# The second norm's root moved from GpSimd to ScalarE and VectorE, and expert weights formed from a signed logit gap

## What was changed

GpSimd no longer raises the variance to a power; ScalarE takes a square root into `devB` and VectorE its reciprocal into `rstdB`. The scatters on GpSimd are split 3, 3 and 2 instead of 3, 2 and 3, and the later two groups wait for the fourth and the seventh high part of the next chunk. ScalarE's Exp of the gap is gone; a row carries the gap itself with a sign, and in the third stage ScalarE forms the logistic function of it for each tile, 128 partitions by up to 4 values, before VectorE multiplies. Sizes of small tiles and names of semaphores that go with it are left out here.

```diff
@@ -827,11 +829,6 @@
                 pool.dma_start(sorted_dram[row:row + TT, :].rearrange("(p r) w -> p r w", p=P),
                                spare_rows[:, k]).then_inc(spares_in, 16)
 
-            def root2(c, q):
-
-                pool_waits((var2_kept, c + 1), (trow_kept, 2 * c - 2), (mask_kept, c - 1))
-                nc.gpsimd.tensor_tensor(rstdB[:, q], varB[:], power[:], ALU.pow).then_inc(rstd2_kept, 1)
-
             def scatter(c, q, first, last, *after):
 
                 pool_waits(*(after if first else ((trow_kept, 2 * c + 2), (posi_kept, c + 1))))
@@ -849,10 +846,8 @@
                 after_first = not isinstance(c, int) or c > 0
                 if after_first:
                     scatter(c - 1, 1 - q, 0, 3)
-                root2(c, q)
-                if after_first:
-                    scatter(c - 1, 1 - q, 3, 5, (rstd2_kept, c + 1))
-                    scatter(c - 1, 1 - q, 5, 2 * RT, turned(AC))
+                    scatter(c - 1, 1 - q, 3, 6, turned(4))
+                    scatter(c - 1, 1 - q, 6, 2 * RT, turned(7))
                 if isinstance(c, int) and c < SPARE:
                     lay_spare(c)
                 if isinstance(c, int) and c == NE:
@@ -1023,9 +1018,17 @@
                 dst = h1tok[:, c * RT:(c + 1) * RT] if isinstance(c, int) else h1tok[:, bass.ds(c * RT, RT)]
                 A(dst.rearrange("p (a b) d -> p a b d", a=2), hl_ps[:, :, :, 0:D], ACT.Copy).then_inc(res_kept, 1)
 
-            def keep_gapexp(c):
-                at_least(act, gap_kept, c + 1)
-                A(top[:, 3], top[:, 2], ACT.Exp).then_inc(gapexp_kept, 1)
+            def keep_dev2(c):
+                at_least(act, var2_kept, c + 1)
+                at_least(act, rstd2_kept, c)
+                A(devB[:], varB[:], ACT.Sqrt).then_inc(dev2_kept, 1)
+
+            def keep_gate(m, i, q):
+                b = (q - 1) % XRING
+                at_least(act, tile_in[b], 16 * ((m // XRING if isinstance(m, int) else i - int(q == 0)) + 1))
+                at_least(act, ytok_kept, m - 1)
+                k = rows_of_tile(m)
+                A(gate[:, b % 2, 0:k], tin[:, b, 0:k, D + 1], ACT.Sigmoid).then_inc(gate_kept, 1)
 
             def keep_x(n, q):
                 at_least(act, xt_done, n + 1)
@@ -1046,8 +1049,6 @@
                 for j in range(AC):
                     if more:
                         keep_aTh(c + 1, j)
-                    if j == 0 and (not isinstance(c, int) or c > 0):
-                        keep_gapexp(c - 1)
                     if not more and j == 0:
                         keep_x(0, 0)
                     if j == 1:
@@ -1057,13 +1058,13 @@
                         keep_squares(c, q, j - 2)
                         if not more:
                             keep_hid(0, j - 2)
+                    if j == 4:
+                        keep_dev2(c)
                     if j == AC - 1:
                         keep_trow(c, q, 0)
                         if not more:
                             keep_hid(0, 2)
                         keep_trow(c, q, 1)
-                        if not more:
-                            keep_gapexp(c)
                     if isinstance(c, int) and 1 <= c <= NE and j == 0:
                         act.wait_ge(ws_2[c - 1], 16)
                         A(w2split[:, c - 1, :, 0], w2raw[:, c - 1, :, 1], ACT.Copy).then_inc(high_kept, 1)
@@ -1092,6 +1093,7 @@
                 if is_tile(n - 1):
                     e = act.value_load(whosei[0:1, n - 1:n] if isinstance(n, int) else whosei[0:1, bass.ds(n - 1, 1)],
                                        min_val=0, max_val=NE - 1)
+                    keep_gate(n - 1, i, q)
                 if is_tile(n) and not first:
                     keep_hid(n, 1)
                 if is_tile(n - 1):
@@ -1274,6 +1276,11 @@
                 at_least(dve, rstd2_kept, c)
                 V.tensor_scalar(varB[:], varB[:], EPS, None, ALU.add).then_inc(var2_kept, 1)
 
+            def keep_rstd2(c, q):
+                at_least(dve, dev2_kept, c + 1)
+                at_least(dve, trow_kept, 2 * c - 2)
+                V.reciprocal(rstdB[:, q], devB[:]).then_inc(rstd2_kept, 1)
+
             step_no = [0]
             wide = lambda a: a.unsqueeze(2).to_broadcast([P, RT, NE])
 
@@ -1331,21 +1338,16 @@
 
             def weigh(c, q):
 
-                at_least(dve, gapexp_kept, c + 1)
+                at_least(dve, gap_kept, c + 1)
                 at_least(dve, scattered[q], 16 * 2 * RT * (c // 2) if isinstance(c, int) else 8 * 2 * RT * (c - q))
                 dve.wait_ge(goal_kept, SETUP)
-                both = [P, 2, RT]
                 mine = trow[:, q, :, :, D:D + 1].bitcast(I32)
-                step_no[0] += 2
-                V.tensor_tensor(top[:, 10], top[:, 4], top[:, 5], ALU.is_gt).then_inc(route, 1)
-                V.tensor_tensor(top[:, 11], top[:, 5], top[:, 4], ALU.is_gt).then_inc(route, 1)
-                link(c, V.tensor_scalar(top[:, 6], top[:, 3], 1.0, None, ALU.add))
-                step_no[0] += 1
-                V.reciprocal(top[:, 7], top[:, 6]).then_inc(route, 1)
+                gaps = trow[:, q, :, :, D + 1:D + 2].rearrange("p k r o -> p k (r o)")
+                link(c, V.tensor_tensor(top[:, 10], top[:, 4], top[:, 5], ALU.is_gt))
                 V.tensor_scalar(mine, mine, 2 * CT, None, ALU.add)
-                link(c, V.tensor_tensor(top[:, 8:10], top[:, 10:12], top[:, 3].unsqueeze(1).to_broadcast(both), ALU.max))
-                V.tensor_tensor(trow[:, q, :, :, D + 1:D + 2].rearrange("p k r o -> p k (r o)"), top[:, 8:10],
-                                top[:, 7].unsqueeze(1).to_broadcast(both), ALU.mult)
+                link(c, V.tensor_scalar(top[:, 11], top[:, 10], -2.0, 1.0, ALU.mult, ALU.add))
+                V.tensor_tensor(gaps[:, 0], top[:, 11], top[:, 2], ALU.mult)
+                V.scalar_tensor_tensor(gaps[:, 1], top[:, 11], -1.0, top[:, 2], ALU.mult, ALU.mult)
 
             def rows_of(c, q):
 
@@ -1431,6 +1433,7 @@
                     if j == 5:
                         if not more:
                             low_hid(0, 0)
+                        keep_rstd2(c, q)
                         take_logits(c, q)
                         largest(c, 0)
                     if not more and j == 6:
@@ -1544,13 +1547,14 @@
 
             def weigh_y(m, b):
                 at_least(dve, yt_done, m + 1)
+                at_least(dve, gate_kept, m + 1)
                 if isinstance(m, int):
                     at_least(dve, y_out[b % 2], results_sent(m - 2))
                 else:
                     dve.wait_ge(y_out[b % 2], 8 * TR * (m - b % 2) - SHORT * (1 - b % 2))
                 k = rows_of_tile(m)
                 V.tensor_tensor(ytok[:, b % 2, 0:k], yt_ps[:, 0:k * D].rearrange("p (r d) -> p r d", r=k),
-                                tin[:, b, 0:k, D + 1:D + 2].to_broadcast([P, k, D]), ALU.mult).then_inc(ytok_kept, 1)
+                                gate[:, b % 2, 0:k].unsqueeze(2).to_broadcast([P, k, D]), ALU.mult).then_inc(ytok_kept, 1)
 
             def tile(n, i, q):
                 if is_tile(n) and not (isinstance(n, int) and n == 0):
```

More of the change, by code:

```diff
@@ L189, in build @@
         power = sb("power", [P, GB])
+        gate = sb("gate", [P, 2, TR])
         rank = sb("rank", [P, RT, NE])
@@ L264, in build @@
         square = sb("square", [P, RT, D], stack=second)
-        sb("behind_tiles", [P, 1072], stack=second)
+        sb("behind_tiles", [P, 1068], stack=second)
         lgraw = sb("lgraw", [P, RT, NE + 1], stack=second)
@@ L268, in build @@
         varB = sb("varB", [P, RT], stack=second)
+        devB = sb("devB", [P, RT], stack=second)
         rstdB = sb("rstdB", [P, 2, RT], stack=second)
@@ L366, in build @@
             "aT_done", "aTh_kept", "aTl_kept", "proj_done", "h1_kept"))
[L367 to L370, removed]
+        wrc_done, wrc_kept, lean_kept, square_kept, var2_kept, dev2_kept, rstd2_kept, shift_kept = (sem(n) for n in (
+            "wrc_done", "wrc_kept", "lean_kept", "square_kept", "var2_kept", "dev2_kept", "rstd2_kept", "shift_kept"))
+        route, mask_kept, gap_kept, gate_kept, count_done, posi_kept = (sem(n) for n in (
+            "route", "mask_kept", "gap_kept", "gate_kept", "count_done", "posi_kept"))
         trow_kept, res_done, res_kept, goal_kept = (sem(n) for n in (
@@ L394, in build @@
         Z_THEN = {1: 4, 2: 6, 6: 10}
-        NR = 25
+        NR = 22
         block = ctx.enter_context(nc.Block())
```

## What the kernel has to compute

```python
h = _L0_tok_ref(x, W, b)                        # x (128, 750, 32) -> h (128, 92, 128)
h = h + _L0_attn_ref(_layernorm(h), Wq, Wk, Wv, Wlt)
h = h + _L0_ffn_ref(_layernorm(h), Wr, br, W1, b1, W2, b2)

def _layernorm(x, eps=1e-05):
    m, v = mean(x), var(x)                      # over the last axis
    return (x - m) / sqrt(v + eps)

def _L0_ffn_ref(x, Wr, br, W1, b1, W2, b2):     # 8 experts, K = 2
    gates = softmax(t @ Wr + br)
    top_vals, top_idx = top_k(gates, 2)
    top_vals = top_vals / top_vals.sum(-1)
    combine = einsum('tk,tke->te', top_vals, one_hot(top_idx, 8))
    for e in range(8):
        out = out + combine[:, e:e+1] * (relu(t @ W1[e] + b1[e]) @ W2[e] + b2[e])
```

## The kernel as it stood

| what | value |
|---|---|
| time, median of 3 runs | 1499.92 us |
| the profiled execution, time and span | 1500.72 us, 1498.9 us |
| busy: PE, DVE, ACT, POOL | 1399.7, 1184.3, 1008.2, 788.0 us |
| a stretch of the second stage, 856.0 to 868.7 us: PE, DVE, ACT, POOL busy | 11.44, 10.23, 9.01, 9.72 us |
| the third stage, 1110 to 1400 us: PE, DVE, ACT, POOL busy | 275.28, 187.52, 151.44, 175.59 us |
| granted TensorE clock, mean | 0.979 |
| chain that ended last: PE, DVE, POOL, issue | 70%, 11%, 7%, 7% |

### Its profile

The page is one execution under the profiler, slowest core; times in us unless marked ns, Lnnn a source line. Parts: engine busy times, 40 slices in busy tenths (PEclk is TensorE's granted clock), DMA queues, the critical chain, the costliest instruction groups (busy, mean ns, idle before and its releaser), DMA issues.

```text
span 1498.9 us, 32061 instructions
## 1 busy us (share of the span) xinstructions
PE 1399.7 (93%) x7812; PEld 1121.1 (75%) x7812; DVE 1184.3 (79%) x3231; ACT 1008.2 (67%) x2311; POOL 788.0 (53%) x888
## 2 busy tenths in 40 slices
PE   5899999999999999999998988898987999999993
PEld 4677888888888888888886766666765888888871
DVE  2988898989899898989897688777777766666655
ACT  2677887878887888878786666666654555555540
POOL 1675444444444444444442477767666565665561
PEclk8999999999999999999999999999999999999997
DMA  3422222222222222222224988777755787777779
GB/s 85 154 76 73 88 100 76 91 80 87 87 80 91 76 91 80 101 80 91 79 78 144 297 273 273 219 233 227 223 172 198 279 292 254 249 251 246 243 284 362
DMA packets 180725, 245.76 MB, mean 164 GB/s; under 512 B 32641, under 2 KB 143761, under 8 KB 180657
## 3 DMA queue, kind: packets, MB, share of 16 engines
q1 hardware_dynamic: 159872, 206.57, 41.5%
q0 software_dynamic: 13920, 31.33, 6.4%
q10 hardware_dynamic: 6864, 7.09, 1.4%
HBM read 99.85 MB, written 89.51 MB: 126 GB/s over the span
## 4 chain that ended last, share of the span: by engine, by line
PE 70%; DVE 11%; POOL 7%; issue 7%; DMA 2%; ACT 2%; SPq 1%; DVEq 0%; POOLq 0%; ACTq 0%
PE bank L403 15%; PE bank L405 13%; PE bank L404 13%; PE pair_ps L1690 10%; PE bank L1621 5%; PE bank L1715 5%; POOL sorted_scratch L839 5%; PE pair_ps L1854 1%; PE bank L1611 1%; POOL rstdB L833 1%; PE bank L1789 1%; DMA yearly<-y_scratch 1%; PE pair_ps L405 1%; PE pair_ps L403 1%; PE bank L1629 1%
## 5 line engine op out<-in xcount | busy, mean ns | idle before, releaser
L697 POOL TENSOR_TENSOR prob<-expo,inv 92x368 f32<-92x368 f32 x256 | 205.0, 801 | 394.6 <-DVE inv L1219 394.6
L874 POOL DMA_INDIRECT y_scratch<-ytok,tin x198 | 194.0, 980 | 124.1 <-issue 91.9
L839 POOL DMA_INDIRECT sorted_scratch<-trow,posi x184 | 180.2, 979 | 96.0 <-issue 57.5
L1690 PE MATMUL pair_ps<-z,xnT 128*92 128x368 f32 x512 | 201.3, 475 | 0.0
L1212 DVE TENSOR_REDUCE peak<-pair_ps 92x4 f32<-92x368 f32 x256 | 136.1, 532 | 73.2 <-PE pair_ps L1690 73.1
L1403 DVE SCALAR_TENSOR_TENSOR hid_l<-bank,hid_h 128x512 fp32r<-128x512 f32 (+1 forms) x159 | 103.5, 655 | 93.7 <-ACT hid_h L1040 92.7
L914 ACT ACTIVATE z<-bank 128x368 f32<-128x368 f32 x254 | 121.2, 477 | 63.0 <-PE bank L405 55.9
L953 ACT ACTIVATE w2s<-bank 128x368 fp32r<-128x368 f32 x256 | 122.5, 478 | 47.4 <-PE bank L405 43.0
L960 ACT ACTIVATE expo<-cent 92x368 f32<-92x368 f32 x256 | 130.4, 509 | 31.2 <-DVE cent L1224 28.2
L1040 ACT ACTIVATE hid_h<-bank 128x512 fp32r<-128x512 f32 (+1 forms) x159 | 90.5, 569 | 78.9 <-PE bank L405 78.3
L1239 DVE TENSOR_TENSOR w2s<-bank,w2s 128x368 fp32r<-128x368 f32 x256 | 136.2, 532 | 6.0 <-ACT w2s L953 3.1
(11 more groups left out here) (274 smaller groups left out, 3875.3 us busy)
## 6 DMA issues: line engine op xcount, KB each, us to landing
ax_scratch<-val SPq DMA_DIRECT2D x64, 736.0 KB, 3.8
arow<-ax_scratch SPq DMA_DIRECT2D x92, 512.0 KB
w1t<-w1s SPq DMA_DIRECT2D x53, 512.0 KB, 3.2
w2t<-w2s SPq DMA_DIRECT2D x53, 512.0 KB, 3.0
tin<-sorted_scratch SPq DMA_DIRECT2D x46, 260.0 KB
xin<-in_x_dram SPq DMA_DIRECT2D x32, 372.0 KB
ywide<-y_scratch SPq DMA_DIRECT2D x32, 256.0 KB, 7.2
h_scratch<-hP SPq DMA_DIRECT2D x32, 184.0 KB, 5.1
```

The costliest lines, as they stand in the source:

```text
L697: nc.gpsimd.tensor_tensor(prob[:, k % 2], expo[:, k % 2], inv[:, k % 2].unsqueeze(2).to_broadcast([S, HH, S]), ALU.mult).then_inc(prob_kep ...
L839: pool.indirect_dma_start(out=sorted_dram, out_offset=bass.IndirectOffsetOnAxis(ap=posi[:, q, choice, r:r + 1], axis=0), in_=trow[:, q, ch ...
L874: pool.indirect_dma_start(out=y_dram, out_offset=bass.IndirectOffsetOnAxis(ap=tin[:, b, r, D:D + 1].bitcast(I32), axis=0), in_=ytok[:, b % ...
L1690: mm(score_ps[k % 2][0:S, 0:GT], xnT[:, q, b * S:(b + 1) * S], z[:, b, half * HH:(half + 1) * HH, :], start=True, stop=True).then_inc(scor ...
```

## A guess before measuring

The prediction took the chunk-to-chunk routing chain, running through VectorE and other engines, as the bound, with TensorE close behind. It summed 1499.9 - 14 (root) - 2 (weights) + 3 (table loads, logistic) = 1487 us, range 1477 to 1497, 8 times in 10.

## Timing with the edit

The kernel now needs 1.3% less time.

The changed kernel took 1479.97 us (median of 4 runs, 1478.51 to 1481.42) against 1500.18 us for the kernel before on the same chip: a ratio of 0.9865 with a 95% interval of 0.9848 to 0.9883, 20.2 us less. The prediction was 1487 us with 1477 to 1497.

What follows compares the result with a forecast made beforehand.

Steps and rivals of the forecast that it cites:

- What bounds the stage: Routing stage: each chunk's route hangs on the one before; TensorE becomes the limit only after about 1.2 us a chunk.
- The root's term: Routing stage, variance to shift: root ready after VectorE's two low parts, 0.6 us a chunk less, 14 us in 23.
- The weights' term: Routing weights lose a reciprocal and the wait for Exp: some 0.3 us of VectorE a chunk, a third counted, 2 us.
- The table loads and the logistic function: Two more table loads, 1.3 us each, and 53 small logistic operations in the TensorE-bound expert part: 3 us added for both.
- The strongest way to the other side: Sqrt's table lacks Copy, Square or Identity: two loads in each of 23 chunks, 59 us, 1543 us; slower given 0.10.

## Looking back

### Why the prediction was right, and which of its terms were off

The forecast was 1487 us, with a range of 1477 to 1497; the kernel took 1479.97 us. So the saving was 20 us where 13 were forecast.

**The main cause.** VectorE runs the routing of each of the 23 chunks in order, and every chunk's route hangs on the one before. Before the change it stood 19.5 us in all before the shift, waiting for GpSimd's root. That root stood behind an indirect scatter of 0.97 us, began 1.3 to 1.8 us after the variance in 17 of the 23 chunks, and took 1.04 us itself. Two rows of GpSimd before the change, in a chunk whose variance was ready at 1007.37 us:

```profile
1007.71 0.97 POOL L839 DMA_INDIRECT sorted_scratch<-trow,posi  x1 [0.30 <-DVE varB L1275]
1008.70 1.04 POOL L833 TENSOR_TENSOR rstdB<-varB,power 128x4 f32<-128x4 f32 x1
```

After the change ScalarE's square root (0.24 us) is ready while VectorE is still at two low parts (remainders of the next chunk's operand, 0.69 us each) that it has to do anyway. The leg from the end of the variance to the start of the shift fell from 2.67 to 1.74 us (means of chunks 2 to 23), 20.6 us in 22 chunks, and the kernel from 1500.18 to 1479.97 us. With the root's part alone and a plain copy in the place of the exponential the ratio was 0.9866, and that of the whole change 0.9865; with one operation more in that leg (0.69 us alone, 0.6 behind another) the kernel took 15.0 us more.

**What bounds the stage: right.** The forecast said that the chain through VectorE sets the pace and not TensorE, which would stop a gain of over 1.2 us a chunk. The period fell by 1.02 us. TensorE is now busy 223.0 of 234 us in the middle of the stage, so that limit is near: with ScalarE's copy of h1 taken out of its leg, that leg fell by 0.37 us and the next rose by 0.28 us, as VectorE's low part waited for ScalarE and that for TensorE. No gain could be told in the time (1480.62 us, runs from 1474 to 1485), though the profile has 2.8 us less in the stage.

**The root's term: the mechanism right, the size too small.** It was worth 14 us by the forecast: 0.6 us a chunk, from 2.46 us in one chunk near 1007 us. The end of the leg was right (forecast 1.83 us, in one chunk after it 1.78). The start was not typical: the leg was 2.9 us in most of the first nine chunks, and its mean was 2.67. GpSimd also issued seven plain DMAs of 0.60 us there (843.9 to 927.0 us), between the scatters, which fits a later root; this was not tested. The 19.5 us of VectorE's waiting for the root, which the forecast quotes and did not count with, give 0.85 us a chunk over 23 chunks, and that is nearer to the 0.94 measured than the 0.6 of one chunk. This term, 20.6 us where 14 were counted, carries nearly all of the 7 us between 1487 and 1480.

**The weights' term: 2 us counted, neither shown nor refuted by the times.** A third of 0.3 us a chunk was counted for the shorter work on VectorE, as it stands beside the turn of h1 by TensorE. With the weights' part alone, which brings the logistic functions and their table load with it, the kernel took 1499.38 us against 1499.59, ratio 1.0006: its interval (0.9994 to 1.0018) runs from 0.9 us less to 2.7 us more. The stage itself, from the first h1 to the last sum of the mask, was 289.5 us with that part and 293.6 before, and 271.4 us in the changed kernel against 273.3 with the root's part and a copy for Exp: 2 to 4 us less, in one profile each. The part has another use besides: see the next point but one.

**The table loads and the logistic function: 3 us counted, about 1.6 seen.** One load of 1.28 us fell into the first chunk's leg (3.1 us, 1.5 before). In the third stage the load and 53 operations of 0.21 us cost nothing that shows: without them the changed kernel took 1480.23 us (interval some 4 us to either side), and the stretch from the first weighted result to the last was 316.4 us before and 315.8 after.

**The strongest way to the other side: its condition was not met, and its price is too high for the alternation that was run.** It asked that the square root's table lack Copy, Square or Identity, so that tables change twice a chunk, for 59 us. The changed kernel has one load before its 23 roots, and Copy, Square and Identity run between them. The Trainium skill, "ScalarE: Activation LUTs", section "Table sets: the hidden batching unit", says that cheap functions lie in every set while exp and sqrt have sets of their own; the trace agrees with both halves, since Copy and Identity needed no load beside the root, and with Exp kept in the chunk there were 46 loads of 1283 ns. That kernel took 1505.31 us, and 1477.74 with a copy in the place of Exp: 27.6 us, not 59, because the load in front of Exp hid where ScalarE waits 2.1 us for TensorE: only the leg with the other load grew, by 1.27 us. So the root's move alone would have made the kernel slower by 0.5%. The weights' part, which by itself shows no gain in the time, is what pays for the root's: it takes the last exponential out of the stage.

**What the forecast did not ask: whether the root had to leave GpSimd.** It did not. With the root on GpSimd behind the second scatter and not the third the kernel took 1487.63 us. GpSimd then went from scatter to scatter and came late in 11 of 22 chunks; it also stood 0.83 us behind the root, whose end the next scatter waits for. With that wait also replaced, by one for high parts of the next chunk, it took 1480.92 us, ratio 0.9884 (0.9860 to 0.9907), which cannot be told from the change (0.9848 to 0.9883). Its period was 12.02 us, though, against 11.83. With that wait replaced and the root left behind the third scatter it took 1497.62 us. Behind the first scatter, with the wait kept, it took 1493.45 us: there the leg fell to 1.99 us, but the scatters came later and the wait moved to the rows' buffer (ScalarE, 11.3 us). And an unread root on GpSimd, added to the changed kernel, cost nothing (1478.34 us). So the cost was lateness: how long the root stood in GpSimd's queue, and not its 1.04 us.

**Open.** Profiles scatter at the start of the second stage: the changed kernel's first h1 came 2.8 us later than before. Over the fourteen profiles, with the same code ahead of it but for tile places, the first h1 came between 832.9 and 842.6 us, and TensorE's granted clock parts them. In four profiles it stayed at 1.00 of full speed (2.4 GHz) from 812 to 844 us, and the first h1 came at 832.9 to 833.6; in the other ten a slice of 4 us had a mean of 0.50 to 0.57 (near 1.2 GHz), and it came at 834.4 to 842.6. Before the change that was 824 to 828 us, behind slices in which TensorE was busy 2.13 and 2.68 of 4 us; after it, 824 to 832 us, behind slices of 2.62 and 2.53. Why it fell in some profiles and not in others stays open; a gain of a few us is not read from one span.

### What to carry to other kernels

In a loop that runs through several engines, price a wait by its sum over the stage (here 19.5 us over 23 chunks), not by one chunk. Before an operation is moved to a faster engine, see what stands in front of it and what waits for it in its own queue: on GpSimd an earlier place for the root and another wait for the scatters behind it gave 19 us as well. And if a new function goes to ScalarE, look for the other functions of the same loop: one exponential left in it cost 27.6 us, all of it by the table load that stood in the chain; the other load fell where ScalarE waited anyway and cost nothing.

### What the runs showed of the hardware

A table load took 1283 ns each time, and the next operation began right behind it: the root at 1009.63 us after a load from 1008.34. The Trainium skill, "ScalarE: Activation LUTs", section "What ACT_TABLE_LOAD costs", gives the same 1283 ns and some 1380 ns for a drain besides; no row here shows such a drain, as ScalarE's operation before that load ended at 1008.32 us, and the leg that holds it grew by 1.27 us in the mean.

An indirect scatter that follows a root on GpSimd began 0.83 us after the root's end where it waited for the root (the median in each of four kernels, the one before among them), and 0.19 us after it where it waited for something else (0.19 or 0.20 in each of three kernels). So on GpSimd's queue a wait for its own last operation cost 0.64 us.
